# Indices of the last four tiles one by one, and two pieces of work moved from VectorE to ScalarE

**Trace summary.** The page is one execution under the profiler, slowest core; times in us unless marked ns, Lnnn a source line. Parts: engine busy times, 40 slices in busy tenths (PEclk is TensorE's granted clock), DMA queues, the critical chain, the costliest instruction groups (busy, mean ns, idle before and its releaser), DMA issues.

```text
span 764.3 us, 16416 instructions
## 1 busy us (share of the span) xinstructions
PE 368.1 (48%) x6364; PEld 320.9 (42%) x6364; DVE 443.6 (58%) x1774; ACT 590.0 (77%) x485; POOL 417.7 (55%) x403
## 2 busy tenths in 40 slices
PE   5941322627254363726446372644637264475435
PEld 4831211627143252715335261533527253374435
DVE  4584317274562827456383745637373574869796
ACT  2894666796878879697877969697887978789854
POOL 1010476728375573727567373746637377775573
PEclk9955555755557575655656565565656556576565
DMA  8999999999999999999999999999999999999951
GB/s 344 427 386 429 421 404 408 406 421 407 411 409 405 420 405 414 406 411 408 407 416 404 413 403 411 406 407 414 400 401 404 407 407 398 407 381 409 416 185 37
DMA packets 34286, 299.56 MB, mean 392 GB/s; under 512 B 9242, under 2 KB 11306, under 8 KB 17056
## 3 DMA queue, kind: packets, MB, share of 16 engines
q1 hardware_dynamic: 21312, 276.97, 88.5%
q0 software_dynamic: 12896, 21.54, 8.0%
HBM read 298.32 MB, written 8.45 MB: 401 GB/s over the span
## 4 chain that ended last, share of the span: by engine, by line
DMA 65%; ACT 19%; issue 7%; DVE 5%; PE 3%; ACTq 0%; DVEq 0%
DMA adj_ring<-adj_t 65%; ACT mask_ring L430 13%; ACT L439 2%; ACT agg L440 2%; ACT expd L439 1%; PE psum L1046 1%; PE psum L1092 1%; ACT x_turn L455 1%; PE psum L1033 1%; DVE pack_tmp L529 0%; DVE pack_sum L532 0%; ACT L447 0%; DVE vals L744 0%; DVE left L592 0%; DVE x_all L795 0%
## 5 line engine op out<-in xcount | busy, mean ns | idle before, releaser
L430 ACT ACTIVATE mask_ring<-adj_ring,half 128x2048 bf16<-128x2048 int32 x256 | 498.3, 1999 | 138.0 <-DMA adj_ring<-adj_t 136.1
L402 POOL DMA_INDIRECT vals<-table,nbr_i x320 | 347.0, 1084 | 266.8 <-DVE nbr_i L644 144.5
L1061 PE MATMUL psum<-pack,mask_ring 128*128 128x8 bf16 x4096 | 146.4, 168 | 358.9 <-ACT mask_ring L430 358.9
L1061 PEld LDWEIGHTS psum<-pack,mask_ring 128*128 128x128 bf16 x4096 | 129.3, 103 | 398.4 <-ACT mask_ring L430 391.3
L1092 PE MATMUL psum<-vals,ident 128*128 128x129 f32 x640 | 125.6, 364 | 4.6 <-DVE vals L744 3.6
L1092 PEld LDWEIGHTS psum<-vals,ident 128*128 128x128 f32 x640 | 113.4, 269 | 4.8 <-DVE vals L744 4.8
L590 DVE MAX8 word<-psum 128x8 f32<-128x512 f32 x64 | 44.7, 698 | 117.8 <-PE psum L1061 117.6
L408 POOL DMA_INDIRECT vals<-table,over_i x64 | 65.0, 1016 | 19.5 <-issue 19.5
L765 DVE TENSOR_SCALAR den<-psum 128x4 f32<-128x4 f32 (+2 forms) x20 | 3.1, 156 | 79.8 <-PE psum L1095 79.8
L744 DVE TENSOR_TENSOR vals<-vals,wgt 128x2580 f32<-128x2580 f32 (+2 forms) x20 | 46.3, 2315 | 0.7
L595 DVE MAX8 word<-left 128x8 f32<-128x512 f32 x64 | 44.5, 695 | 2.2
(11 more groups left out here) (130 smaller groups left out, 479.7 us busy)
## 6 DMA issues: line engine op xcount, KB each, us to landing
adj_ring<-adj_t SPq DMA_DIRECT2D x127, 2048.0 KB
vals<-table,nbr_i POOLq DMA_INDIRECT x320
table<-vals POOLq DMA_DIRECT2D x4, 1040.0 KB, 21.5
x_all<-x SPq DMA_DIRECT2D x8, 512.0 KB, 6.5
out<-x_all SPq DMA_DIRECT2D x1, 3328.0 KB
adj_ring<-adj_t SPq DMA_DIRECT2D x2, 1024.0 KB, 17.3
vals<-table,over_i POOLq DMA_INDIRECT x64, 6.8
out<-x_all SPq DMA_DIRECT2D x5, 128.0 KB
```

The lines of the kernel that those rows point to most:

```text
L402: nc.gpsimd.indirect_dma_start(out=found[:, k, t, s, :], out_offset=None, in_=table, in_offset=bass.IndirectOffsetOnAxis(ap=nbr_i[:, k, t, ...
L430: nc.scalar.activation(mask_ring[:, n % RM].rearrange("p q i -> p (q i)"), adj_ring[:, m % RA, n % DS * CJ:(n % DS + 1) * CJ].rearrange("p ...
L1061: op = nc.tensor.matmul(psum[:, it % 4, at:at + WJ], mask_ring[:, n % RM, q, :], pack[:, :], start=False, stop=True, skip_group_check=True)
```

**Timings so far.**

| what | value |
|---|---|
| median of 3 runs | 765.6 us (765.06 to 767.35) |
| profiled execution, own time | 766.39 us |
| its span in the trace | 764.3 us |
| ScalarE (ACT) busy | 590.0 us, 77% |
| VectorE (DVE) busy | 443.6 us, 58% |
| GpSimd (POOL) busy | 417.7 us, 55% |
| TensorE (PE) busy | 368.1 us, 48% |
| chain that ended last | DMA 65%, ACT 19%, issue 7%, DVE 5%, PE 3% |

**Reference program.**

```python
Wh = h @ W
e = leaky_relu(Wh @ a[:128] + (Wh @ a[128:]).T, 0.2)
attention = softmax(where(adj > 0, e, -9e15), axis=1)
x = _layernorm(x + elu(attention @ Wh), axis=-1)
```

**Modification.** Decoding is split in two. `first` gives the five gathered indices of a unit, `others` the rest of a batch. A unit is a batch, except that tiles 60 to 63 are a unit each. GpSimd waits for a unit's indices rather than a batch's. For batch `NB - 3` (tiles 60, 61) VectorE works out the weights only, and ScalarE multiplies the gathered rows by them, in ten activations. For batch `NB - 4` (tiles 58, 59) VectorE works out the inverse deviation and a shift, and ScalarE norms both tiles. The order of steps at the end is changed to fit.

```diff
+    units = batches[:-3] + [[t] for b in batches[-3:] for t in b]
+    units_of = [[u for u, tiles in enumerate(units) if tiles[0] in b] for b in batches]
...
             for n in range(NB):
-                pool.wait_ge(s_idx, 2 * n + 2)
...
+                for u in units_of[n]:
+                    pool.wait_ge(s_idx, 2 * u + 2)
...
+            def normed(n):
+
+                g2 = group[n] % 2
+                act.wait_ge(s_shift, 1)
+                for t in range(local[n].start, local[n].stop):
+                    op = nc.scalar.activation(x_all[:, TG * group[n] + t, :], res[:, g2, t, :], ACT.Identity,
+                                              bias=shift[:, g2, t, 0:1], scale=rstd[:, g2, t, 0:1])
+                op.then_inc(s_yact, 1)
+
+            def weighted(n):
+
+                g2 = group[n] % 2
+                act.wait_ge(s_w, n + 1)
+                for t in range(local[n].start, local[n].stop):
+                    for s in range(ND):
+                        op = nc.scalar.activation(found[:, g2, t, s, 0:FV], found[:, g2, t, s, 0:FV], ACT.Copy,
+                                                  scale=wgt[:, t, s:s + 1])
+                op.then_inc(s_mul, 1)
...
             elu(NB - 4)
+            weighted(NB - 3)
             sqrt_var(NB - 4)
             elu(NB - 3)
             elu(NB - 2)
+            normed(NB - 4)
             sqrt_var(NB - 3)
...
+                if n == NB - 4:
+                    nc.vector.scalar_tensor_tensor(out=shift[:, g2, ts, :], in0=moments[:, g2, ts, 0:1], scalar=-1.0,
+                                                   in1=rstd[:, g2, ts, :], op0=ALU.mult, op1=ALU.mult
+                                                   ).then_inc(s_shift, 1)
+                    return
...
                 if it == NT - 4:
+                    first(NB - 3)
                     listed(NB - 4)
...
                 if it == NT - 3:
+                    first(NB - 2)
                     joined(NB - 5)
-                    decode(NB - 3)
+                    others(NB - 3)
...
                 if it == NT - 2:
+                    first(NB - 1)
                     listed(NB - 3)
-                    decode(NB - 2)
+                    others(NB - 2)
                     inverse(NB - 4)
             positions(NB - 2)
+            first(NB)
             listed(NB - 2)
-            decode(NB - 1)
             weights(NB - 3)
+            others(NB - 1)
+            spreads(NB - 3)
             positions(NB - 1)
-            spreads(NB - 3)
             joined(NB - 4)
...
                 if t == local[n].start:
-                    pe.wait_ge(s_mac, n + 1)
+                    if n == NB - 3:
+                        pe.wait_ge(s_mul, 1)
+                    else:
+                        pe.wait_ge(s_mac, n + 1 if n < NB - 3 else n)
```

More of the change, by code:

```diff
@@ L164, in gat_norm @@
         sdev = sb("sdev", [P, 2, TG, 1])
+        shift = sb("shift", [P, 2, TG, 1])
         rstd = sb("rstd", [P, 2, TG, 1])
@@ L211, in gat_norm @@
         s_dec = sem("s_dec")
+        s_rest = sem("s_rest")
         s_sel = sem("s_sel")
@@ L238, in gat_norm @@
         s_y = sem("s_y")
+        s_shift = sem("s_shift")
+        s_yact = sem("s_yact")
+        s_mul = sem("s_mul")
         s_adj_last = sem("s_adj_last")
@@ L335, in _ @@
                 tiles = slice(batches[n][0], batches[n][-1] + 1)
-                sp.wait_ge(s_y, n + 1)
+                if n == NB - 4:
+                    sp.wait_ge(s_yact, 1)
+                else:
+                    sp.wait_ge(s_y, n + 1 if n < NB - 4 else n)
                 sp.dma_start(out_rows[:, tiles, :], x_all[:, tiles, :]).then_inc(s_out, 16)
@@ L340, in _ @@
             with sp.If(sp.value_load(wide[0:1, 0:1]) > 0):
-                sp.wait_ge(s_y, NB)
+                sp.wait_ge(s_y, NB - 1)
+                sp.wait_ge(s_yact, 1)
                 sp.wait_ge(s_out, 16 * (1 + NB - FOURS))
@@ L396, in _ @@
                 k = group[n] % 2
-                pool.wait_ge(s_idx, 2 * n + 2)
                 if group[n] >= 2:
                     pool.wait_ge(s_prod, sum(1 for g in group if g <= group[n] - 2))
[L400 to L405, removed]
+                for u in units_of[n]:
+                    pool.wait_ge(s_idx, 2 * u + 2)
+                    for t in (tile % TG for tile in units[u]):
+                        for s in range(ND):
+                            nc.gpsimd.indirect_dma_start(
+                                out=found[:, k, t, s, :], out_offset=None, in_=table,
+                                in_offset=bass.IndirectOffsetOnAxis(ap=nbr_i[:, k, t, s:s + 1], axis=0),
+                                bounds_check=N, oob_is_err=False).then_inc(s_near[n % SN], 16)
                 pool.wait_ge(s_idx_o, n + 1)
@@ L595, in words @@
                 nc.vector.max(out=word[:, t, 8:16], in_=left[:, :]).then_inc(s_top, 1)
[L597 to L623, removed]
@@ new lines, in _, with level, strip @@
+            FST = 10
+            RST = 13
+            def level(ts, k, done):
+                bits = rest[k][:, ts, :].bitcast(I32)
+                nc.vector.tensor_scalar(expo[k][:, ts, :], bits, 23, None,
+                                        ALU.logical_shift_right).then_inc(done, 1)
+                nc.vector.tensor_scalar(lead[k][:, ts, :], bits, 0x7F800000, None,
+                                        ALU.bitwise_and).then_inc(done, 1)
+            def strip(ts, k, done):
+                nc.vector.tensor_tensor(rest[k + 1][:, ts, :], rest[k][:, ts, :],
+                                        lead[k][:, ts, :].bitcast(F32), ALU.subtract).then_inc(done, 1)
@@ new lines, in second, with first @@
+            def second(ts, k):
+                nc.vector.scalar_tensor_tensor(out=more[:, ts, k - 1, :], in0=expo[k][:, ts, :],
+                                               scalar=float(STEP), in1=base[:, ts, :], op0=ALU.mult,
+                                               op1=ALU.subtract).then_inc(s_rest, 1)
+            def first(u):
+                d0, g2 = u * FST, units[u][0] // TG % 2
+                ts = slice(units[u][0] % TG, units[u][-1] % TG + 1)
+                dve.wait_ge(s_top, 2 * (units[u][-1] + 1))
@@ L634, in decode @@
                 dve.wait_ge(s_dec, d0 + 4)
-                level(0)
+                level(ts, 0, s_dec)
                 dve.wait_ge(s_dec, d0 + 6)
@@ L639, in decode @@
                 dve.wait_ge(s_dec, d0 + 7)
-                strip(0)
+                strip(ts, 0, s_dec)
                 dve.wait_ge(s_dec, d0 + 8)
@@ L646, in decode, with others @@
                                         ALU.is_lt).then_inc(s_dec, 1)
[L647 to L659, removed]
+            def others(n):
+                T, ts, r0 = size[n], local[n], n * RST
+                tiles = slice(batches[n][0], batches[n][-1] + 1)
+                dve.wait_ge(s_dec, FST * (units_of[n][-1] + 1))
+                level(ts, 1, s_rest)
+                dve.wait_ge(s_rest, r0 + 1)
+                second(ts, 1)
+                dve.wait_ge(s_rest, r0 + 2)
+                strip(ts, 1, s_rest)
+                dve.wait_ge(s_rest, r0 + 4)
+                level(ts, 2, s_rest)
+                dve.wait_ge(s_rest, r0 + 5)
+                second(ts, 2)
+                dve.wait_ge(s_rest, r0 + 6)
+                strip(ts, 2, s_rest)
+                dve.wait_ge(s_rest, r0 + 7)
                 for t in range(ts.start, ts.stop):
@@ L662, in decode @@
                 op.then_inc(s_sel, 1)
-                dve.wait_ge(s_dec, d0 + 18)
+                dve.wait_ge(s_rest, r0 + 8)
                 dve.wait_ge(s_flags, 4 + 3 * n)
@@ L671, in decode @@
                 nc.vector.tensor_scalar(nbr[:, ts, KW:KW + NX], most[:, ts, :], -1.0, None,
-                                        ALU.mult).then_inc(s_dec, 1)
+                                        ALU.mult).then_inc(s_rest, 1)
                 nc.vector.tensor_tensor(f_more[:, 0:T], f_more[:, 0:T], most[:, ts, NX - 1],
                                         ALU.max).then_inc(s_flags, 1)
-                dve.wait_ge(s_dec, d0 + 19)
+                dve.wait_ge(s_rest, r0 + 9)
                 nc.vector.tensor_scalar(live[:, ts, :], nbr[:, ts, ND:KW + NX], float(N), None,
-                                        ALU.is_lt).then_inc(s_dec, 1)
-                dve.wait_ge(s_dec, d0 + 20)
+                                        ALU.is_lt).then_inc(s_rest, 1)
+                dve.wait_ge(s_rest, r0 + 10)
                 with nc.allow_low_precision("whole numbers below 20"):
@@ L681, in decode @@
                 nc.vector.scalar_tensor_tensor(out=listed_j[:, ts, :], in0=nbr[:, ts, ND:KW + NX], scalar=-NONE,
-                                               in1=live[:, ts, :], op0=ALU.add, op1=ALU.mult).then_inc(s_dec, 1)
+                                               in1=live[:, ts, :], op0=ALU.add, op1=ALU.mult).then_inc(s_rest, 1)
```

(12 more changed lines are left out.)

**Effect.** Change in run time: -0.25%.

The kernel after takes 764.21 us (median of 14 runs, 763.03 to 765.08), the kernel before on the same chip 765.71 us (14 runs). The ratio is 0.9975, with a 95% interval of 0.9968 to 0.9983.

A forecast was written before the change was run, and what follows sets the result against it. VectorE and TensorE were taken to set the end by turns, not GpSimd's gathers. The terms summed as 765.6 - 1.2 - 0.4 + 0.2 = 764.2 us, with a range of 762.2 to 766.0 us.

The forecast's parts named there:

- The products start 1.2 us earlier: Products of tiles 60 and 61: multiply of 1.50 us leaves VectorE ahead of tile 63's one-hot rows; 1.2 us gained.
- The cost that I had put into it: VectorE before tile 63's one-hot rows: the moved order places the spread of tiles 60 and 61 there, 0.6 us.
- ScalarE's ten multiplies end near 743 us, in time: ScalarE's idle 10.14 us before its square root: ten multiplies at 0.38 us each, less overlap, end near 743 us.
- The strongest way to the other side: Late ScalarE multiplies hold products of 60 and 61, then the table load before the exponentials: 768 us; slower has chance 0.08.
- A shift of about 0.2 us on VectorE replaces the norm of 58 and 59 of 0.60 us: 0.4 us: VectorE ahead of the last tile's weights: a shift of about 0.2 us replaces the 0.60 us norm, gaining 0.4 us.
- The last product starts 1.6 us earlier, and the tail behind it keeps its length: TensorE's last product, at 756.20 us before, starts 1.6 us earlier; the tail behind it is unchanged in length.
- Gathers issued earlier cost 0.2 us at the end of the adjacency: End of the adjacency: earlier gathers share the DMA engines with it, losing 0.2 us.
- Indices tile by tile let gathers start earlier; that lies off the path and buys nearly nothing: GpSimd's gathers of tiles 60 and 61: start some 5 us earlier, but off the path, for nearly no gain.

**Why the forecast time held, and which step of it did not.**

The main cause of the gain is that the products of tiles 60 and 61 start earlier: from VectorE's first look at the words of tile 63 (its packed signs) it takes 9.94 us to them and took 11.41 us before. TensorE comes to these products only after it has compacted the list of tile 63, and for that it needs VectorE's one-hot rows. Three parts of the change bring the gain about together. ScalarE does the multiply; the weights of the pair come ahead of the longer part of tile 63's decoding, so that ScalarE has time for it; and the earlier gathers have the rows there when these weights want them. With the multiply alone put back on VectorE the stretch was 11.49 us and the kernel took 765.69 us; with the gathers of 60 and 61 alone held to about their old place, 11.67 us and 765.39 us; with the multiply on ScalarE but everything else as before, 11.61 us and 765.82 us. The kernel before took 765.98 us beside these, and the intervals of all three ratios contain 1; the kernel after has 0.9975 (0.9968 to 0.9983). The order of the weights was not taken back by itself: in the last of these kernels the gathers were late too, but the weights there waited for no row, and the products waited 1.74 us for ScalarE.

- **The products start 1.2 us earlier.** The mechanism held: multiply off VectorE ahead of tile 63's one-hot rows, then compaction, then products. Its size was a little low, 1.47 us in that stretch. The cost that I had put into it, the spread of the pair placed ahead of the one-hot rows, is real: with the spread put back behind them, the stretch took 9.08 us instead of 9.94 us, of which 0.21 us is a one-hot instruction that took less there. That kernel took 763.55 us, ratio 0.9969 (0.9958 to 0.998), which is not clear of the kernel after.
- **ScalarE's ten multiplies end near 743 us, in time.** They took 3.04 us and ended at 742.44 us, and the products came at 743.87 us. The strongest way to the other side, multiplies that run late, does happen, but in another kernel: with the multiply on ScalarE and the old order of steps the products waited 1.74 us for ScalarE, which cost the gain and no more (765.82 us).
- **A shift of about 0.2 us on VectorE replaces the norm of 58 and 59 of 0.60 us: 0.4 us.** A shift of 0.16 us did, and from the denominators to the weights of tile 63 it took 0.44 us less. The experiments did not take this part by itself.
- **The last product starts 1.6 us earlier, and the tail behind it keeps its length.** In the two traces it started 2.22 us earlier, at 753.98 us instead of 756.20 us. In the profiled executions TensorE did the last product (five matmuls of the program, ten records) in 1.38 us at a granted clock of 1.00 (2.4 GHz) and before in 2.52 us at 0.50 (1.2 GHz). Only 0.27 us of that reached the stretch from the weights of tile 63 to the exponentials, because ScalarE's table load became the last thing to wait for. The three stretches, 1.47, 0.44 and 0.27 us, with 0.22 us in the products of 60 and 61 and 0.08 us before the words, less 0.08 us lost behind the exponentials, make up the 2.4 us between the two spans. The medians are 1.50 us apart, so two single executions overstate what was won.
- **Gathers issued earlier cost 0.2 us at the end of the adjacency.** No run shows this term, and none rules it out: with the early gathers VectorE first looked at the words of tile 63 at 733.93, 734.37 and 735.17 us in three kernels, and without them at 734.01, 734.17 and 734.81 us, one trace each. That scatter is wider than 0.2 us.
- **Indices tile by tile let gathers start earlier; that lies off the path and buys nearly nothing.** This step failed. I had looked at one reader of the gathers, the weights of tile 63, which were in time before and also with the gathers held back. The reader that matters is the weights of 60 and 61, which the change moves from 741.91 to 739.00 us. With the gathers held back the rows of 60 and 61 landed 8.16 us behind the last issue, VectorE waited 1.50 us for them, and the ratio to before was 0.9994 instead of 0.9975. The trace of the kernel before agrees: the last recorded update of the semaphore that counts these rows came at 740.78 us, 1.13 us ahead of 741.91 us but 1.78 us behind 739.00 us. So the early gathers would have bought nothing in the old order of steps, and the new order needs them.

The sum came out at 764.2 us all the same, since it was a sum over the path of the whole change, which includes the early gathers; the wrong statement would have misled whoever dropped that part as useless. That it met the median of 764.21 us to a hundredth is luck: a gain 0.3 us larger than its term and a cost that no run shows stand in it, and single executions of the kernel after lie between 763.03 and 765.08 us.

**What to carry to other kernels.**

Slack belongs to one order of steps. When a change asks for data earlier, compare its landing with the new time of asking, for each reader that moved, before a part of the change is called off the path. When work moves to a slower engine, look at when its inputs are ready there: the ten multiplies took 3.04 us on ScalarE against 1.50 us on VectorE, so with the weights at their old time they ended too late and nothing was won. With the weights 2.91 us earlier they ended 1.38 us earlier than VectorE's multiply had (742.44 against 743.82 us).

**What the runs showed of the hardware.**

In the kernel whose gathers of tiles 60 and 61 were held back, their last gather, of 128 rows, was issued at 733.30 us and the rows were complete 8.16 us later, while the fastest gather in the trace before took 2.5 us from issue to landing. The DMA view of that kernel from 726 to 730 us (packets, MB, share of the 16 engines' time) shows what the first of these ten gathers met:

```profile
q1 hardware_dynamic: 77, 1.66, 97.7%
q0 software_dynamic: 61, 0.12, 8.0%
```

There q1 held the engines for 97.7% of the time; the gathers are on q0. Most of q1's work there is the store of the finished rows: 57 of its 77 packets have the 26,624 bytes that this store moves for each partition. The last packet of this size ended at 740.54 us, and the rows were complete at 741.47 us; in the kernel before these times were 739.76 and 740.78 us. That this backlog is why the rows came so late fits, but no run here took the store away. The Trainium skill (DMA: Bandwidth & Descriptors, "Queues, rings and completion order", the paragraph "Arbitration") says that a DMA engine goes round its queues packet by packet; by that rule, a gather beside a large store has to share each engine with it. No run here tells this rule from another one.

ScalarE did the ten multiplies, with Copy, between the ELU of tiles 58 and 59, which ended at 735.74 us, and a table load at 742.46 us for the square root, with no load of their own; the norm with Identity at 751.60 us had none either. The Trainium skill (ScalarE: Activation LUTs, "Table sets: the hidden batching unit") has copy and identity in every set, and the trace agrees.

TensorE's granted clock was 1.00 (2.4 GHz) in the last product after, behind an idle time of 3.15 us, and 0.50 (1.2 GHz) before, behind 3.59 us, as the timeline and the windows above show. It makes 1.14 us in that product. In the four experiments the same product took 1.38 us with the gathers held back, 1.56 us with the multiply alone on ScalarE (behind 3.59 us again), 1.82 us with the multiply back on VectorE and 2.05 us with the spread behind the one-hot rows. So no trace shows that the change sets the clock there, and single spans are a poorer measure of this change than medians or stretches between two events.
